# Four transformer blocks on eight cores: the last block's distance scaling, softmax sums and tail rearranged, and head groups joined in pairs before the output projection

**Profiler page.** The page is one execution under the profiler, slowest core; times in us unless marked ns, Lnnn a source line. Parts: engine busy times, 40 slices in busy tenths (PEclk is TensorE's granted clock), DMA queues, the critical chain, the costliest instruction groups (busy, mean ns, idle before and its releaser), DMA issues. The chain is left out here.

```text
span 402.3 us, 7328 instructions; the slowest of 8 cores (396.7 to 402.3 us)
## 1 busy us (share of the span) xinstructions
PE 359.6 (89%) x2722; PEld 291.2 (72%) x2722; DVE 263.0 (65%) x612; ACT 217.0 (54%) x464; POOL 149.5 (37%) x239
## 2 busy tenths in 40 slices
PE   7789999989899999899967999999999968888776
PEld 6677778989777776599966767765799955544676
DVE  0852397765988776257457978874277649997452
ACT  4294253620666568735533755668446239877152
POOL 1698364000257007543100294009260108655010
PEclk9999999995899999999989999999999998999999
DMA  6999059934262000000093431000000492000000
GB/s 166 327 344 298 6 114 215 195 102 131 75 211 79 3 0 2 2 2 1 11 226 89 148 114 73 2 3 2 2 5 2 106 309 84 2 2 0 2 1 28
DMA packets 13272, 34.98 MB, mean 87 GB/s; under 512 B 1754, under 2 KB 9243, under 8 KB 11180
## 3 DMA queue, kind: packets, MB, share of 16 engines
q1 hardware_dynamic: 12884, 34.18, 29.6%
q10 hardware_dynamic: 352, 0.33, 0.4%
HBM read 26.70 MB, written 0.28 MB: 67 GB/s over the span
## 5 line engine op out<-in xcount | busy, mean ns | idle before, releaser
L1200 ACT ACTIVATE probsT<-ps 128x512 f32<-128x512 f32 x128 | 73.6, 599 | 39.5 <-PE ps L846 36.4
L490 POOL TENSOR_TENSOR rstd<-veps,neg_half 128x2 f32<-128x2 f32 x15 | 10.5, 701 | 146.7 <-DVE veps L1420 125.3
L846 PE MATMUL ps<-q_ring,k_ring 128*128 128x256 f32 x256 | 55.0, 298 | 3.2 <-ACT probsT L1200 1.8
L846 PEld LDWEIGHTS ps<-q_ring,k_ring 128*128 128x128 f32 x256 | 42.1, 189 | 14.6 <-ACT probsT L1200 7.3
L1548 DVE TENSOR_REDUCE neg_max<-ps 128x1 f32<-128x512 f32 x64 | 41.6, 683 | 13.6 <-PE ps L796 13.3
L520 POOL TENSOR_TENSOR w_lo<-w,w_hi 128x256 fp32r<-128x256 f32 x64 | 47.1, 766 | 0.0
L1257 ACT ACTIVATE hid_hi<-ps,vec 128x256 fp32r<-128x256 f32 x56 | 26.6, 476 | 34.2 <-PE ps L1024 34.0
L1538 DVE TENSOR_REDUCE neg_part<-ps 128x2 f32<-128x512 f32 x64 | 39.8, 680 | 7.1 <-PE ps L788 7.0
L1681 DVE TENSOR_TENSOR hid_lo<-ps,hid_hi 128x256 fp32r<-128x256 f32 x56 | 23.4, 421 | 22.9 <-ACT ps L1258 22.9
L788 PE MATMUL ps<-k_ring,q_ring 125*128 125x256 f32 x128 | 29.9, 340 | 6.8 <-issue 4.7
L859 PE MATMUL ps<-probsT,v_aug 128*32 128x256 f32 x512 | 34.3, 385 | 0.0
(11 more groups left out here) (161 smaller groups left out, 859.0 us busy)
## 6 DMA issues: line engine op xcount, KB each, us to landing
w<-in_w SPq DMA_DIRECT2D x8, 1024.0 KB, 6.2
q_ring<-stage SPq DMA_DIRECT2D x15, 256.0 KB, 3.6
ada_rest<-in_ada_w SPq DMA_DIRECT2D x1, 3584.0 KB, 27.9
w_qkv<-in_wqkv SPq DMA_DIRECT2D x4, 768.0 KB, 6.7
k_ring<-stage SPq DMA_DIRECT2D x11, 256.0 KB, 3.7
q_ring<-zeros_ones SPq DMA_DIRECT2D x5, 512.0 KB, 9.2
k_ring<-zeros_ones SPq DMA_DIRECT2D x5, 512.0 KB, 19.2
w_o<-in_wo SPq DMA_DIRECT2D x3, 512.0 KB, 3.5
```

What stands on the lines that cost most here:

```text
L846: last = mm(ps[:, TS[u % 2], NC * j:NC * (j + 1)], k_ring[:, k_head(l, i), P * kt:P * (kt + 1)], q_ring[:, c, i, :], start=True, stop=True)
L1200: A(probsT[:, prob_tile(u), :], ps[:, TS[u % 2], :], ACT.Exp).then_inc(S["exp_done"], 1)
```

**Old kernel.**

| quantity | value |
|---|---|
| time, median of 3 runs | 403.97 us |
| lowest and highest of the runs | 403.85 and 431.66 us |
| the profiled execution's own time | 404.08 us |
| its span on the slowest core | 402.3 us |
| spans of the eight cores | 396.7 to 402.3 us |
| PE busy | 359.6 us, 89% |
| PEld busy (weight loads) | 291.2 us, 72% |
| DVE busy | 263.0 us, 65% |
| ACT busy | 217.0 us, 54% |
| POOL busy | 149.5 us, 37% |

**Task.**

```python
qkv = (h @ Wqkv).reshape(B, L, 3, H, hd)
...
scores = jnp.einsum('bhqd,bhkd->bhqk', q, k) / np.sqrt(hd).astype(np.float32)
scores = scores - torus_dist[:, None, :, :] * torus_scale[None, :, None, None]
pad = ~mask[:, None, None, :]
scores = jnp.where(pad, NEG_INF, scores)
attn = jax.nn.softmax(scores, axis=-1)
attn = jnp.nan_to_num(attn, nan=0.0)
out = jnp.einsum('bhqk,bhkd->bhqd', attn, v)
out = jnp.transpose(out, (0, 2, 1, 3)).reshape(B, L, D)
x = x + out @ Wout
h2 = layer_norm(x, ln2_g, ln2_b)
x = x + (jax.nn.gelu(h2 @ W1 + b1) @ W2 + b2)
```

**Patch.** Of the last block, even heads have both distance tiles scaled by GpSimd, in three buffers in turn, and odd heads by VectorE. The first two groups take their sums from the columns of ones, turned by TensorE, and their exponentials no longer sum; the other two sum as before. After the last unit the order of TensorE's work is: the turn, the projection of the first pair, the turn of the last reciprocals, the last group's values, the projection of the second pair. In blocks 1 to 3 odd groups have the ones before the values (`value_cols`), so that an even and an odd group fill different partitions; reciprocals are written to the own half only, the odd group is added to the even one (`out_joined`), and the output weights are joined in the same way, so that one matmul takes a pair. Ones for `v_aug` and zeros for `w_o` are set on GpSimd at the start. In the last block GpSimd's order of work is changed with it.

```diff
+PAIRS = G // 2
+VG = GH * Q4 + HD
+VT = (G - 1) * VG + GH * Q4 - HD
...
 LAG3T, LAG3E = 4, 2
 POOL_HEADS = 2
+POOL_AHEAD = 3
 U3 = H * CT
+DEN_TURNED = 2
+DTR3_AT = {GU * g + 19: g for g in range(DEN_TURNED)}
+REC3_AT = {**{s: g for s, g in DTR3_AT.items()}, GU * 3 + 5: 2, U3 + LAG3T - 1: 3}
+SPREAD3_AT = {22: 0, 30: 1, 34: 2}
+NORM3_AT = {23: 0, 31: 1, U3 + LAG3T: 2, U3 + LAG3T + 1: 3}
+PROJ3_AT = U3 + LAG3T
...
-PROJ_AT = {gg: SPREAD_AT[gg] + 2 for gg in range(G)}
+PROJ_AT = {gg: SPREAD_AT[gg] + 2 for gg in range(1, G, 2)}
...
-        dist_h = [sb_at(gates_at, "dist_h0", [P, CT, N]),
-                  sb_at(w_qkv_at, "dist_h1", [P, CT, N])]
+        dist_pool = [sb_at(at, f"dist_pool{n}", [P, CT, N]) for n, at in enumerate((gates_at, w_qkv_at, w_qkv_at + 4 * KB))]
+        dist_dve = sb_at(w_qkv_at + 8 * KB, "dist_dve", [P, CT, N])
...
+        def value_cols(l, kt, g, j):
+
+            at = VT * kt + VG * g - HD * (g % 2) + Q4 * (0 if l == 1 else j)
+            return slice(at, at + Q4)
...
+        def den_col(gg):
+            return 0 if gg % 2 else HD
...
-                sp.dma_start(w_o[:], wo[l - 1]).then_inc(S["ld_wo"], 16)
+                if l == 1:
+                    sp.wait_ge(S["wo_cleared"], 1)
+                sp.dma_start(w_o[:, 0:PAIRS, :], wo[l - 1][:, 0:G:2, :]).then_inc(S["ld_wo"], 16)
+                sp.dma_start(w_o[HD:P, PAIRS:G, :], wo[l - 1][0:P - HD, 1:G:2, :]).then_inc(S["ld_wo"], 16)
...
-            nc.gpsimd.memset(v_aug[:, :, :, HD:Q4], 1.0).then_inc(S["v_ones"], 1)
+            nc.gpsimd.memset(v_aug[:], 1.0).then_inc(S["v_ones"], 1)
+            nc.gpsimd.memset(w_o[0:HD, PAIRS:G, :], 0.0).then_inc(S["wo_cleared"], 1)
...
             def scale_weights(l):
 
-                pool.wait_ge(S["ld_wo"], 16 * (l + 1))
-                for g in range(G):
-                    last = TT(w_o[:, g, :], w_o[:, g, :], gates[:, 2 * (l - 1), :], ALU.mult)
+                pool.wait_ge(S["ld_wo"], 16 * 2 * l + 16)
+                for p in range(PAIRS):
+                    last = TT(w_o[:, p, :], w_o[:, p, :], w_o[:, PAIRS + p, :], ALU.add)
+                last.then_inc(S["wo_joined"], 1)
+                if l == LAST:
+                    return
+                pool.wait_ge(S["wo_joined"], l)
+                for p in range(PAIRS):
+                    last = TT(w_o[:, p, :], w_o[:, p, :], gates[:, 2 * (l - 1), :], ALU.mult)
...
                     def scale_dist(i):
-                        if i >= 2:
-
-                            pool.wait_ge(S["max3_ready"], CT * (i - 1))
-                        elif i:
-
-                            pool.wait_ge(S["v_summed"], seq(LAST, 1))
-                        TT(dist_h[i % 2][:, 1, :], dist[:, 1, :], tsc[:, i:i + 1].broadcast_to([P, N]), ALU.mult).then_inc(S["dist_scaled_pool"], 1)
-
-
-                    parts = H // POOL_HEADS // 2
+                        if i >= POOL_HEADS * POOL_AHEAD:
+
+                            pool.wait_ge(S["max3_ready"], CT * (i - POOL_HEADS * POOL_AHEAD + 1))
+                        for qt in range(CT):
+                            TT(dist_of(i)[:, qt, :], dist[:, qt, :], tsc[:, i:i + 1].broadcast_to([P, N]), ALU.mult).then_inc(S["dist_scaled_pool"], 1)
+
+                    def split_w1(m):
+                        pool.wait_ge(S["ld_w1"], 16 * (LAST + 1))
+                        c = slice(D * m, D * (m + 1))
+                        split_part(w_1[:, :, c], w1_hi[:, :, c], w1_lo[:, :, c], "w1_split" if m == F // D - 1 else None)
+
                     pool.wait_ge(S["z_ready"], norm(l, 0, 1))
                     scale_dist(0)
-                    for n in range(2 * parts):
-                        if n + 1 < 2 * parts:
-                            scale_dist(POOL_HEADS * (n + 1))
-                        m = n % parts
-                        if n < parts:
-                            pool.wait_ge(S["ld_w1"], 16 * (l + 1))
-                            c = slice(F // parts * m, F // parts * (m + 1))
-                            split_part(w_1[:, :, c], w1_hi[:, :, c], w1_lo[:, :, c], "w1_split" if m == parts - 1 else None)
-                        else:
-                            pool.wait_ge(S["ld_w2"], 16 * (l + 1))
-                            f = slice(FT // parts * m, FT // parts * (m + 1))
-                            split_part(w_2[:, f, :], w2_hi[:, f, :], w2_lo[:, f, :], "w2_split" if m == parts - 1 else None)
+
+                    pool.wait_ge(S["v_summed"], seq(LAST, 1))
+                    scale_dist(2)
+                    scale_dist(4)
+                    scale_weights(l)
+                    for m in range(F // D):
...
                 for i in range(CT):
-                    for k in range(kt):
-                        last = mm(ps[:, W[0], D * i:D * (i + 1)], va[:, c, k, P * i:P * (i + 1)], w_o[:, k, :],
-                                  start=(k == 0), stop=(k == kt - 1))
+                    for k in range(DT):
+                        last = mm(ps[:, W[0], D * i:D * (i + 1)], va[:, c, k if l == 0 else 2 * k, P * i:P * (i + 1)], w_o[:, k, :],
+                                  start=(k == 0), stop=(k == DT - 1))
                 last.then_inc(S["proj_done"], 1)
...
-            def proj_part(l, g):
-
-                if g == 0:
-                    pe.wait_ge(S["ld_wo"], 16 * (l + 1))
-                    if l < LAST:
-                        pe.wait_ge(S["wo_scaled"], l)
-                pe.wait_ge(S["out_normed"], group(l, g))
+            def proj_part(l, p):
+
+                if p == 0:
+                    pe.wait_ge(S["wo_joined" if l == LAST else "wo_scaled"], l)
+                pe.wait_ge(S["out_joined"], pair(l, 0, p))
                 for i in range(CT):
 
-                    last = mm(ps[:, W[0], D * i:D * (i + 1)], va[:, 0, g, P * i:P * (i + 1)], w_o[:, g, :],
-                              start=(g == 0 and i == 0), stop=(g == G - 1), skip_group_check=True)
-                if g == G - 1:
+                    last = mm(ps[:, W[0], D * i:D * (i + 1)], va[:, 0, 2 * p, P * i:P * (i + 1)], w_o[:, p, :],
+                              start=(p == 0 and i == 0), stop=(p == PAIRS - 1), skip_group_check=True)
+                if p == PAIRS - 1:
                     last.then_inc(S["proj_done"], 1)
...
-                for s in range(U3 + LAG3T + LAG3E + 2 + LAG3V):
+                for s in range(U3 + LAG3T + 1):
                     if s < U3:
                         scores3(s)
                     u = s - LAG3T
                     if 0 <= u < U3:
                         turn3(u)
                     u -= LAG3E + 1
-                    k = (u + 1) % GU
-                    if GU - 1 <= u < U3 + NT - 1 and k < NT:
-                        g = (u + 1) // GU - 1
-                        values3(g, k)
-                        if k == NT - 1:
-                            if g:
-                                proj_part(LAST, g - 1)
-                            spread3(g)
-                proj_part(LAST, G - 1)
+                    if GU - 1 <= u < U3 - GU + NT - 1 and (u + 1) % GU < NT:
+                        values3((u + 1) // GU - 1, (u + 1) % GU)
+                    if s in DTR3_AT:
+                        turn_denominators(LAST, DTR3_AT[s])
+                    if s in SPREAD3_AT:
+                        spread_reciprocals(LAST, SPREAD3_AT[s])
+                    if s == PROJ3_AT:
+                        proj_part(LAST, 0)
+                spread_reciprocals(LAST, G - 1)
+                for k in range(NT):
+                    values3(G - 1, k)
+                proj_part(LAST, PAIRS - 1)
...
             def exp3(u):
                 act.wait_ge(S["max3_ready"], u + 1)
-                A(probs3[:, u % P3, :], probs3[:, u % P3, :], ACT.Exp, bias=neg_max3[:, u:u + 1], scale=-1.0,
-                  accum_out=den3[:, u % CT, u // CT:u // CT + 1]).then_inc(S["p3_ready"], 1)
+                tile, shift_by = probs3[:, u % P3, :], neg_max3[:, u:u + 1]
+                if u // GU < DEN_TURNED:
+                    A(tile, tile, ACT.Exp, bias=shift_by, scale=-1.0).then_inc(S["p3_ready"], 1)
+                else:
+                    A(tile, tile, ACT.Exp, bias=shift_by, scale=-1.0, accum_out=den3[:, u % CT, u // CT:u // CT + 1]).then_inc(S["p3_ready"], 1)
...
+                if n == 1:
+                    dve.wait_ge(S["rec_cleared"], 1)
                 V.reciprocal(rec[:, gg % 2, :, :], den).then_inc(S["rec_ready"], 1)
                 dve.wait_ge(S["rec_ready"], n)
-                V.tensor_copy(rec_x[:, gg % 2, :, :].rearrange("p i (j e) -> p i j e", j=GH),
-                              rec[:, gg % 2, :, :].unsqueeze(3).broadcast_to([P, CT, GH, Q4])).then_inc(S["rec_spread"], 1)
+                own = slice(HD, Q4) if gg % 2 else slice(0, HD)
+                wide = rec[:, gg % 2, :, :].unsqueeze(3).broadcast_to([P, CT, GH, HD])
```

(143 more changed lines are left out.)

5 lines of the change are left out of this document (1 added, 4 removed).

**After the run.** Run time went down by 2.5%.

| | before | after |
|---|---|---|
| median of all executions | 403.91 us | 395.13 us |
| profiled execution: time | 404.08 us | 392.44 us |
| profiled execution: span of its slowest core | 402.3 us | 390.6 us |
| PE / DVE / ACT / POOL busy | 359.6 / 263.0 / 217.0 / 149.5 us | 345.9 / 262.0 / 215.3 / 162.0 us |

The ratio of the times is 0.9753, with a 95% interval of 0.972 to 0.9787: faster by about 10 us.

What follows compares the result with a forecast made beforehand. The prediction took VectorE to bound the last block's attention and TensorE blocks 1 and 2. Loop 4.5, tail 2.5 and joined pairs 4 us made 11 us off 403.97, so 393.0 us, range 387 to 399.

Steps and rivals of the forecast that it cites:

- TensorE bounds blocks 1 and 2; the joined pairs give 4 us: Blocks 1 and 2: eight projection parts of 1.13 us dropped, 9.0 us of TensorE, counted as 4 us gained.
- VectorE sets the pace of the loop; without the even heads' scaling 4.5 us: Last block's attention loop: VectorE sets the pace; taking the even heads' scaling off it gains 4.5 us.
- ScalarE becomes the next limit: Last block's loop: exponentials need 23.0 us and ScalarE copies most units out, so not all 5.9 us come back.
- 5.9 us come off VectorE: Last block's loop: the even heads' distance scaling, 5.9 us of VectorE's work, moves to GpSimd.
- The tail gives 2.5 us: After the last exponential: about 2 us from moving projection and turns, perhaps 0.5 us before the last projection.
- The second term: Tail, last values' end to last projection: the 2.7 us gap falls by perhaps 0.5 us, reciprocals being already turned.
- The way to the other side: GpSimd late with even heads: Last block's loop: even heads each wait about 1.5 us, other gains lost, time 412 us; chance of slower 0.04.

**Why the prediction was nearly right, and which steps missed.**

The forecast was 393.0 us with a range of 387 to 399 us; the median was 395.13 us and the ratio puts the gain at 10 us of the 11 us counted. The main cause of the gain is in two places. Blocks 1 and 2 lost half of their projection matmuls while TensorE set their pace: 5.4 us, shown by putting those matmuls back. And the last block's loop over 32 units was paced by VectorE, busy for 38.9 of 40.3 us, and took 3.9 us less once VectorE was relieved, 36.34 us for 40.27 us; putting VectorE's work back took 2.5 of them back. That the sum came within about 2 us of the measured time is in part luck: the pairs gave more than counted, the tail gave 1.5 us less, and 1.45 us ahead of the loop and 0.9 us ahead of block 1 were lost that no term foresaw.

- **TensorE bounds blocks 1 and 2; the joined pairs give 4 us.** The mechanism was right and the size too low. A part is the projection of one group for one half of the queries, four matmul records. Eight parts were counted at 1.13 us each, 9.0 us, of which 4 us were expected on the path. With only the joining undone in blocks 1 and 2 the four stretches of attention and MLP there grew by 5.35 us, 0.67 us a part. The mis-sized term was the price of a part: 1.13 us is from the start of its first matmul to the end of its last, and matmuls overlap their neighbours; the weight loads of a part take 0.73 us of the engine. Eight parts are 5.8 us, and nearly all of it came off. The price was set too high and the share on the path too low, and the two errors partly cancelled. VectorE's adds (0.42 us each) cost nothing that the stretches show. The Trainium skill, "Perfetto Trace Analysis", section "Tensor Engine Instruction (MATMUL, LD_WEIGHTS)", says that the profiler's end of a matmul is estimated and not observed; the 0.67 us saved where the record says 1.13 us agree with taking that end with care.

- **VectorE sets the pace of the loop; without the even heads' scaling 4.5 us.** The mechanism was right: VectorE was busy for 38.9 of 40.3 us. The size fits the whole loop (3.9 us) but not the term it was given for. The loop took 38.84 us with the old scaling, row sums and most of the groups' old work (reciprocals, normalising) put back. From there the new scaling alone brought it to 36.86 us, 2.0 us less, and the new group work and sums alone to 36.97 us, 1.9 us less; with both it was 36.34 us. So the scaling was worth 2.0 us taken alone and 0.6 us as the second saving, and the prediction left the groups' work out. The remaining 1.4 us, between 38.84 and 40.27 us, is in the traces 0.5 us of VectorE's work and 1.0 us in which VectorE waited for scores behind a group's projection, which the change moved out of the loop; neither was tried by itself. The prediction put 5.5 us of VectorE's wait down to the first scores; 4.5 us were that, and the other 1.0 us is this wait.

- **ScalarE becomes the next limit.** Not shown. In the changed loop VectorE is still the busiest engine, 33.6 of 36.3 us on core 6, with 31.4 us for ScalarE and 31.5 us for TensorE; ScalarE waits 4.5 us for VectorE inside the loop, and VectorE 2.0 us for scores (core 2). With ScalarE's row sums put back, 1.5 us of its work, the loop grew by 0.56 us. No run made ScalarE faster, and what holds the loop at 36.3 us is open.

- **5.9 us come off VectorE.** The net was less. The eight odd-head scalings rose from 772 to 1003 ns each, and GpSimd now works beside nearly every one; the median over the cores of all scaling in the loop fell from 12.05 to 7.89 us, 4.2 us. The Trainium skill, "SBUF — State Buffer", section "SBUF: two separate sides", tells of a port pair that GpSimd and some kinds of VectorE instruction can hold only one at a time, for a whole instruction. The trace agrees in the direction: the old 512-wide scaling took 474 ns once with GpSimd idle, and 839 ns on average in the loop. It does not show who held the ports, and one of these scalings took 482 ns with GpSimd's records beside it throughout (core 5).

- **The tail gives 2.5 us.** It gave 1.0 us. The step that failed is that moving another group's projection and turns behind the last turn would take about 2 us from the 5.0 us between the last exponential and the last values. They were moved, and 4.4 us remain: after that exponential starts, three more units have to be turned and copied out over two banks, and the last copy ends at 363.93 us, right before the values at 364.22 us. The second term, 0.5 us between the values and the last projection, was right (2.7 to 2.2 us).

- **Not foreseen: 1.45 us lost ahead of the loop.** With fewer matmuls in the stream, a 16 KB packet of TensorE's instructions fell into the loads of queries and keys, 4.4 us after the first query load instead of 2.9 us before it. Moving it away by 30 idle matmuls in the block before brought the stretch from the query load to the first `max3` from 12.13 to 10.87 us.

- **The way to the other side: GpSimd late with even heads.** It did not happen. On core 2 GpSimd's last scaling starts at 344.0 us, and its tile is used at 357.2 us; over all cores no tile was ready less than 3.9 us before its use.

**What to carry to other kernels.**

Price a matmul that is to be dropped by the spacing of its weight loads, not by the length of its record; where TensorE set the pace here, nearly all of it came back. When an engine paces a loop, list everything it does there, and add up the other engines' busy times too, since they bound what a saving can give. Undoing one of two savings alone can show almost nothing (0.5 to 0.6 us here, where both together were 2.5 us), so undo them together as well. After a change in the number of instructions look where the instruction packets fall.

**What the runs showed of the hardware.**

Instruction packets share the DMA engines with data. A packet of 16 KB mostly took 0.9 to 1.4 us, and came mostly once in 200 to 300 TensorE records. Inside a stretch in which the DMA engines were busy without a break it made the whole wait 1.26 us longer, about its own length. The Trainium skill, "DMA: Bandwidth & Descriptors", section "Why a DMA increments its semaphore by 16 and not by 1", says that a DMA runs on up to 16 engines that finish independently, and is complete only when all have. A delay on one engine would then delay the whole, which fits the 1.26 us; no row here shows which engine finished last.

The longer wait came with a lower clock in the loop. These are stretches of core 2, before and after the first `max3` (busy us of PE, PEld, DVE, ACT and POOL, then the granted clock, DMA share and GB/s): first the kernel before, then the changed one.

```profile
322.50:328.20 5.70, 3.47 (x27) 3.24 (x27) 0.79 (x4) 0.67 (x1) 0.00 (x0) 1.00 1.11 266
328.20:336.20 8.00, 5.26 (x25) 3.19 (x24) 8.00 (x21) 6.38 (x16) 5.50 (x8) 0.93 0.60 252
```

```profile
316.00:321.70 5.70, 2.63 (x21) 2.25 (x19) 0.00 (x0) 0.00 (x0) 2.22 (x3) 1.00 1.12 274
321.70:329.70 8.00, 6.47 (x26) 4.90 (x25) 7.12 (x19) 6.08 (x11) 6.72 (x9) 0.57 0.60 203
```

TensorE did 2.63 us of work in the 5.7 us ahead, where it had done 3.47 us, and then ran most of the loop's first 8 us at the lower level of 1.2 GHz (0.57 on average, against 0.93 before the change). On seven of the eight cores this lasted 6.8 us, where before the change it was 3.4 us on six. With the packet moved, the two cores that kept 2.4 GHz had loops of 34.8 and 35.1 us, but the four with 6.8 us of the lower level still had 35.1 to 37.1 us, so the clock explains the shorter loop there only in part, and that the longer wait is what lowers the clock is likely but not shown.

VectorE's cost of one and the same instruction was different from kernel to kernel. The 512-wide scaling averaged 838 ns on core 5 before the change, where VectorE and GpSimd are released together for an even head, and 575 ns where GpSimd may be up to three even heads ahead. But with the same lead and the groups' old work put back as well it averaged 752 ns, so the lead alone does not give the cost. Over all cores of these three kernels it took 474 to 483 ns with GpSimd idle, and 474 to 1054 ns with GpSimd's records beside it throughout.
